# First self-attention with its values two steps behind the scores, and a reordered start of the first cross-attention

### What is the reference?

```python
x = x + _L0_xattn_ref(_layernorm(x), ctx_1024, ctx_1024, mask, Wq, bq, Wk, bk, Wv, bv, Wo, bo)
x = x + _L0_attn_ref(_layernorm(x), Wq, bq, Wk, bk)
...
def _L0_attn_ref(x, Wq, bq, Wk, bk):          # 16 heads of 8 columns, N = 32 rows
    q = (x @ Wq + bq).reshape(B, N, H, Dh).transpose(0, 2, 1, 3)
    k = (x @ Wk + bk).reshape(B, N, H, Dh).transpose(0, 2, 1, 3)
    v = k
    attn = jax.nn.softmax(jnp.einsum('bhnd,bhmd->bhnm', q, k) * C ** (-0.5), axis=-1)
    out = jnp.einsum('bhnm,bhmd->bhnd', attn, v)
    return out.transpose(0, 2, 1, 3).reshape(B, N, C)
```

### What was edited?

In the self-attention, the product with the values moves from one step behind the scores to two, and with it the division, the residual and the statistics (each one step later); the steps run to one more at the end. On TensorE the order of a step becomes scores, projections, values, transposes of the keys, transposes of the exponentials. On ScalarE the move of the turned exponentials goes from the first place of the step to the place just before the exponential. In the cross-attention's start, five of the eight statistics of the third quarter of x are taken before the wait for the identity matrix, and the dummy exponential that has its function table loaded goes from before the evictions of a_VBL to just before the loop over the batches.

```diff
--- before.py
+++ after.py
@@ -688,7 +688,6 @@
             nc.scalar.activation(LVT[:, :], b_vo[:, 0:B], ACT.Copy).then_inc(pre_ev, 1)
             act.wait_ge(var_ok, 1)
             nc.scalar.activation(rstd, var, ACT.Sqrt).then_inc(std, 1)
-            nc.scalar.activation(warm[:, 1:2], bias[:, 0:1], ACT.Exp)
             for c in range(4):
                 act.wait_ge(vbl_ps, c + 1)
                 nc.scalar.activation(VBL[:, 4 * c:4 * c + 4, :].rearrange("p h d -> p (h d)"), b_s[2 + c % 2][:, :],
@@ -703,6 +702,7 @@
                     act.wait_ge(q_ps, c)
                     nc.scalar.activation(QT[:, (c - 1) * 512:c * 512], b_s[(c - 1) % 2][:, :], ACT.Identity,
                                          bias=bias[:, 0:1]).then_inc(q_ev, 1)
+            nc.scalar.activation(warm[:, 1:2], bias[:, 0:1], ACT.Exp)
             run(act, step, 3)
 
         @block.vector
@@ -767,19 +767,20 @@
                 ins.then_inc(chain, 1)
                 dve.wait_ge(chain, n)
 
-            def row_stats(i):
+            def row_stats(i, first=0, end=8):
                 dve.wait_ge(x_in[i], 16)
-                for t in range(8 * i, 8 * i + 8):
+                for t in range(8 * i + first, 8 * i + end):
                     last = nc.vector.bn_stats(sh.stats[:, t:t + 1, :], sh.X[:, t:t + 1, :])
                 return last
 
             nc.vector.memset(warm[:, 2:3], 0.0).then_inc(warm_ok, 1)
             row_stats(0)
             row_stats(1)
+            row_stats(2, 0, 5)
             dve.wait_ge(ident_done, 1)
             nc.vector.tensor_reduce(sh.sixteenth[:, :], sh.ident[:, :].rearrange("p (h d) -> p h d", h=H),
                                     AX.X, ALU.add).then_inc(masks, 1)
-            row_stats(2)
+            row_stats(2, 5, 8)
             link(row_stats(3))
             stats = sh.stats
             link(nc.vector.tensor_tensor(total, stats[:, :, 1], stats[:, :, 4], ALU.add))
@@ -1388,7 +1389,7 @@
             with eng.Fori(2, NT // 2 - 1) as j:
                 for r in range(2):
                     step(Step(2 * j + r, r, NT))
-            for g in range(NT - 2, NT + 2):
+            for g in range(NT - 2, NT + 3):
                 step(Step(g, g % 2, NT))
 
         @block.tensor
@@ -1409,6 +1410,27 @@
                                                     Q[rows, par, b * SQ:(b + 1) * SQ], KP[rows, par, b, :, :],
                                                     start=True, stop=True, tile_position=(32 * hg, b * SQ))
                     last.then_inc(s_ps, 1)
+                if s.on(-2):
+                    wait(pe, q_ev, g + 2)
+                    wait(pe, k_ev, g + 2)
+                    rhs = sh.XNT[:, ds(P * (g + 2), P)]
+                    nc.tensor.matmul(b_qk[:, P:2 * P], wk_s[:, :], rhs, start=True, stop=True)
+                    nc.tensor.matmul(b_qk[:, 0:P], wq_s[:, :], rhs, start=True, stop=True).then_inc(qk_ps, 1)
+                if s.on(2):
+                    wait(pe, t_ev, g - 1)
+                    wait(pe, v_ok, g - 1)
+                    wait(pe, n_ok, g - 2)
+                    for hg in range(HG):
+                        for b in range(BPT):
+                            last = nc.tensor.matmul(b_o[b * SQ:(b + 1) * SQ, hg * GW:(hg + 1) * GW],
+                                                    ET[:, par, hg, b * SQ:(b + 1) * SQ], VB[:, par, b, hg, :],
+                                                    start=True, stop=True, tile_position=(0, b * SQ))
+                    last.then_inc(o_ps, 1)
+                if s.on(0):
+                    wait(pe, v_ok, g)
+                    for b in range(BPT):
+                        last = nc.tensor.transpose(b_v[:, b * D:(b + 1) * D], KP[:, par, b, :, :], sh.ident[:, :])
+                    last.then_inc(v_ps, 1)
                 if s.on(1):
                     wait(pe, e_ok, g)
                     wait(pe, t_ev, g - 1)
@@ -1416,27 +1438,6 @@
                         last = nc.tensor.transpose(b_t[:, hg * P:(hg + 1) * P], ES[:, 1 - par, hg, :, :],
                                                    sh.ident[:, :])
                     last.then_inc(t_ps, 1)
-                if s.on(-2):
-                    wait(pe, q_ev, g + 2)
-                    wait(pe, k_ev, g + 2)
-                    rhs = sh.XNT[:, ds(P * (g + 2), P)]
-                    nc.tensor.matmul(b_qk[:, P:2 * P], wk_s[:, :], rhs, start=True, stop=True)
-                    nc.tensor.matmul(b_qk[:, 0:P], wq_s[:, :], rhs, start=True, stop=True).then_inc(qk_ps, 1)
-                if s.on(0):
-                    wait(pe, v_ok, g)
-                    for b in range(BPT):
-                        last = nc.tensor.transpose(b_v[:, b * D:(b + 1) * D], KP[:, par, b, :, :], sh.ident[:, :])
-                    last.then_inc(v_ps, 1)
-                if s.on(1):
-                    wait(pe, t_ev, g)
-                    wait(pe, v_ok, g)
-                    wait(pe, n_ok, g - 1)
-                    for hg in range(HG):
-                        for b in range(BPT):
-                            last = nc.tensor.matmul(b_o[b * SQ:(b + 1) * SQ, hg * GW:(hg + 1) * GW],
-                                                    ET[:, 1 - par, hg, b * SQ:(b + 1) * SQ], VB[:, 1 - par, b, hg, :],
-                                                    start=True, stop=True, tile_position=(0, b * SQ))
-                    last.then_inc(o_ps, 1)
 
             run(pe, step)
 
@@ -1449,11 +1450,6 @@
 
             def step(s):
                 g, par = s.g, s.r
-                if s.on(1):
-                    wait(act, t_ps, g)
-                    wait(act, o_ps, g - 2)
-                    nc.scalar.activation(ET[:, 1 - par, :, :].rearrange("p a b -> p (a b)"), b_t[:, :], ACT.Copy
-                                         ).then_inc(t_ev, 1)
                 if s.on(-2):
                     wait(act, qk_ps, g + 3)
                     wait(act, kp_ok, g + 1)
@@ -1467,6 +1463,11 @@
                     wait(act, o_ps, g - 1)
                     nc.scalar.activation(VB[:, par, :, :, 0:SQ].rearrange("p b g d -> p (b g) d"),
                                          b_v[:, :].rearrange("p (c d) -> p c d", d=SQ), ACT.Copy).then_inc(v_ok, 1)
+                if s.on(1):
+                    wait(act, t_ps, g)
+                    wait(act, o_ps, g - 2)
+                    nc.scalar.activation(ET[:, 1 - par, :, :].rearrange("p a b -> p (a b)"), b_t[:, :], ACT.Copy
+                                         ).then_inc(t_ev, 1)
                 if s.on(0):
                     wait(act, d_ok, g + 1)
                     wait(act, t_ps, g - 1)
@@ -1508,9 +1509,9 @@
                     wait(dve, d_ok, g - 1)
                     nc.vector.tensor_reduce(mx[:, par, :].rearrange("p (g h) -> p g h", g=HG), scores, AX.X, ALU.max
                                             ).then_inc(m_ok, 1)
-                if s.on(2):
-                    wait(dve, n_ok, g - 1)
-                    nc.vector.tensor_tensor(sh.X[:, ds(g - 2, 1), :], sh.X[:, ds(g - 2, 1), :],
+                if s.on(3):
+                    wait(dve, n_ok, g - 2)
+                    nc.vector.tensor_tensor(sh.X[:, ds(g - 3, 1), :], sh.X[:, ds(g - 3, 1), :],
                                             ON[:, :, :, :].rearrange("p g h d -> p (g h d)").unsqueeze(1), ALU.add
                                             ).then_inc(x_ok, 1)
                 if s.on(0):
@@ -1519,15 +1520,15 @@
                     nc.vector.tensor_tensor(DS[:, par, :, :, :], scores,
                                             bcast(mx[:, par, :].rearrange("p (g h) -> p g h", g=HG), 3, SQ),
                                             ALU.subtract).then_inc(d_ok, 1)
-                if s.on(1):
-                    wait(dve, o_ps, g)
-                    wait(dve, n_ok, g - 1)
+                if s.on(2):
+                    wait(dve, o_ps, g - 1)
+                    wait(dve, n_ok, g - 2)
                     nc.vector.reciprocal(rden[:, :, :], o[:, :, SQ:GW]).then_inc(r_ok, 1)
+                if s.on(3):
+                    tile_stats(nc, dve, sh, g - 3, x_ok, g - 2)
                 if s.on(2):
-                    tile_stats(nc, dve, sh, g - 2, x_ok, g - 1)
-                if s.on(1):
-                    wait(dve, r_ok, g)
-                    wait(dve, x_ok, g - 1)
+                    wait(dve, r_ok, g - 1)
+                    wait(dve, x_ok, g - 2)
                     nc.vector.tensor_tensor(ON[:, :, :, :], o[:, :, 0:SQ].rearrange("p g (h d) -> p g h d", h=4),
                                             bcast(rden[:, :, :], 3, HD0), ALU.mult).then_inc(n_ok, 1)
 
```

### What does the profiler show before the change?

How to read it: one execution, slowest core, us unless ns; L and a number is a source line. 1 busy time by engine, 2 the same in 40 slices (tenths; PEclk the granted TensorE clock), 3 DMA queues, 4 the chain that set the end, 5 groups by cost and what they waited for, 6 DMA issues and landing times. The chain is left out here.

```text
span 2352.2 us, 78959 instructions
## 1 busy us (share of the span) xinstructions
PE 2040.3 (87%) x26570; PEld 1550.2 (66%) x26570; DVE 1609.9 (68%) x5584; ACT 1425.5 (61%) x3601; POOL 491.6 (21%) x1141
## 2 busy tenths in 40 slices
PE   7999999987789988999999999995565067799999
PEld 4777777766534677999999999994244034344454
DVE  6888888875664337887887887876988888532320
ACT  6999999976633225555555565554878587433321
POOL 3666666643205610000000000000000210000000
PEclk9999999998999999999999999997988556899999
DMA  4222222210106616466565565551000000100000
GB/s 114 82 80 83 79 79 79 80 51 1 29 1 149 142 39 149 108 126 126 109 126 125 110 127 123 111 120 47 0 1 0 0 3 3 51 5 9 4 4 14
DMA packets 260846, 158.11 MB, mean 67 GB/s; under 512 B 40816, under 2 KB 256768, under 8 KB 258304
## 3 DMA queue, kind: packets, MB, share of 16 engines
q1 hardware_dynamic: 259440, 156.26, 28.7%
q10 hardware_dynamic: 1296, 0.40, 0.1%
HBM read 135.34 MB, written 21.23 MB: 67 GB/s over the span
## 5 line engine op out<-in xcount | busy, mean ns | idle before, releaser
L1251 ACT ACTIVATE c_PR<-c_PR,c_nmx 128x257 f32<-128x257 f32 x512 | 252.8, 496 | 80.4 <-DVE c_nmx L1302 80.4
L1294 DVE CUSTOM_DVE_ANT_0 c_PR<-c_b,c_MB 128x257 f32<-128x257 f32 x512 | 215.4, 425 | 114.3 <-PE c_b L1176 110.8
L658 ACT ACTIVATE a_PR<-a_SM,a_nmx 128x257 f32<-128x257 f32 x512 | 253.4, 499 | 4.2 <-issue 3.3
L1187 PE MATMUL c_b<-c_PT,c_C 32*128 32x128 f32 x8192 | 241.1, 273 | 4.5 <-DVE c_PT L1315 2.4
L1187 PEld LDWEIGHTS c_b<-c_PT,c_C 32*128 32x128 f32 x8192 | 234.2, 188 | 9.0 <-issue 5.3
L726 DVE CUSTOM_DVE_ANT_0 a_SM<-a_bs,a_MB 128x257 f32<-128x257 f32 x512 | 188.2, 422 | 63.5 <-PE a_bs L509 41.7
L1176 PE MATMUL c_b<-c_cT,c_QP 128*128 128x257 f32 x1024 | 230.5, 383 | 0.8 <-ACT c_QP L1244 0.8
L1176 PEld LDWEIGHTS c_b<-c_cT,c_QP 128*128 128x128 f32 x1024 | 191.8, 190 | 31.0 <-issue 1.1
L1315 DVE STREAM_TRANSPOSE c_PT<-c_PR 128x256 f32<-128x256 f32 x512 | 181.3, 412 | 0.0
L1256 ACT ACTIVATE c_OT<-c_b 128x512 f32<-128x512 f32 x128 | 76.4, 597 | 170.3 <-PE c_b L1187 170.2
L1144 POOL TENSOR_TENSOR c_XL<-quarter,c_PR 128x16 f32<-128x16 f32 x128 | 27.6, 216 | 652.6 <-DVE c_PR L1310 652.6
(11 more groups left out here) (500 smaller groups left out, 4679.3 us busy)
## 6 DMA issues: line engine op xcount, KB each, us to landing
c_C<-in_ctx_dram SPq DMA_DIRECT2D x512, 128.0 KB, 3.1
a_C<-in_ctx_dram SPq DMA_DIRECT2D x128, 128.0 KB, 2.2
ctxT_dram<-a_cT SPq DMA_DIRECT2D x128, 128.0 KB, 2.0
f_RWB<-f_rw_dram SPq DMA_DIRECT2D x32, 512.0 KB, 9.9
c_cT<-ctxT_dram SPq DMA_DIRECT2D x128, 128.0 KB, 3.2
a_MK<-in_mask_Bx1xSxS_bk_dram SPq DMA_DIRECT2D x128, 32.1 KB, 1.9
X<-in_x_dram SPq DMA_DIRECT2D x4, 512.0 KB, 8.6
g_h<-in_L_ffn_h_w_dram SPq DMA_DIRECT2D x2, 1024.0 KB, 6.9
```

The costliest lines, as they stand in the source:

```text
L658: nc.scalar.activation(PR[:, 1 - par, hg, :], SM[:, 1 - par, hg, :], ACT.Exp, bias=nmx[:, 1 - par, hg:hg + 1], accum_out=den[:, 1 - par, h ...
L1187: last = nc.tensor.matmul(banks[:, h, 0:P], C[rows, b, kb, :], PT[rows, b, kb, :, :], start=(kb == 0), stop=(kb == NKB - 1), tile_position ...
L1251: nc.scalar.activation(PR[:, b, hg, :], PR[:, b, hg, :], ACT.Exp, bias=nmx[:, b, hg:hg + 1], scale=SCALE, accum_out=den[:, b, hg:hg + 1]). ...
L1294: nc.vector.tensor_tensor_reduce(PR[:, b, hg, :], banks[:, hg, 0:SK], MB[:, :], 1.0, NEG1, ALU.add, ALU.max, mx[:, b, hg:hg + 1]).then_inc ...
```

### What were the times without the change?

| | us |
|---|---|
| median of 3 runs | 2354.4 (2346.88 to 2354.85) |
| the profiled execution's own time | 2353.99 |
| its span in the trace | 2352.2 |
| PE busy | 2040.3 (87%) |
| DVE busy | 1609.9 (68%) |
| ACT busy | 1425.5 (61%) |
| GpSimd (POOL) busy | 491.6 (21%) |

### Did it help?

New time over old: 0.9945, so faster.

The changed kernel takes 2338.45 us (2337.18 to 2342.15, 4 runs) against 2352.9 us before (2346.88 to 2354.85, 4 runs): 14.45 us less, a ratio of 0.9945 with a 95% interval of 0.9933 to 0.9956. A second measurement on another occasion, with the kernel before beside it again, gave 0.9951 (0.9935 to 0.9968).

The account below looks back on a forecast made before the run. The prediction took a ring through ScalarE and TensorE in the self-attention to bound the kernel. Savings of 12.9 us from its steps and 0.5 us at the start gave 2354.4 - 13.4 = 2341 us, range 2334.5 to 2347.

Parts of the forecast that it names:

- What bounded the kernel before: Self-attention: a ring through ScalarE and TensorE sets the pace, 3.00 us between exponentials, with ScalarE idle 0.90 us before b_ET.
- That order and lag open it: Self-attention: other moves before b_ET and transposes last on TensorE fill the 0.90 us wait, saving 0.46 us a step.
- The strongest way to the other side: Self-attention: in-order queues make b_VB, then b_ET, wait for late key transposes; 0.4 us more a step, 2367 us; slower 0.05.
- The next limit: Self-attention after the change: the scores' single buffer, 2.35 us, plus 0.19 for the loop's return, 2.54 us a step.
- The number of steps and the ends: Self-attention: 28 of 32 steps gain, first and last ones less; the extra end step adds only instructions, the drain unchanged.
- The kernel's start: Cross-attention's start: the later table load no longer delays the first eviction by 1.4 us; counted as 0.5 us gained.
- the sum: Whole kernel: 13.4 us saved from 2354.4, giving 2341 us; chance of faster by over 0.5% 0.6.
- main term: Self-attention's steps: 0.46 us saved on each of 28 steps, 12.9 us in all.

### Why was the prediction right, and which of its steps were not?

The main cause of the gain is that the self-attention's step fell from 2.95 to 2.54 us, because ScalarE's waiting for the turned exponentials, 0.90 and 0.75 us by turns, got other work in it. Over the 29 steps from the third tile's scores to the last that is 11.9 us of the 14.4 that the trace gains by the end of this block. With the self-attention's change alone, without the edits at the kernel's start, the kernel took 2339.46 us against 2351.18 before.

**What bounded the kernel before: right.** The prediction said that a ring set the step: exponential, its transposes on TensorE, the move of them on ScalarE, two projections and the values' operand on ScalarE, next exponential. After the change the move has no idle time ahead of it and the step is shorter, while all engines have the same busy time. The size was read from one of two kinds of step, though: exponentials are 2.92 and 3.00 us apart by turns (they begin at 584.88, 587.80 and 590.80), and the 29 steps take 2.95 on average.

**That order and lag open it: right for both together.** The prediction took them as one. Each half alone is slower than the kernel before: the lag of two steps with the old order 2363.49 us, the new order with the old lag 2367.66 us. With the order alone, TensorE stands 0.89 us in each step for the move that its own transposes have just released; the lag takes that wait away. With the lag alone, the two slots of the values' operand make it wait for the product at the end of TensorE's step, and the ring grows to 3.25 us; the order, with the product ahead of the transposes, takes that away.

**The strongest way to the other side: not what happened, but its mechanism was real.** The prediction feared that in-order queues would make a longer ring, with the values' operand waiting for the transposes of the keys, and 2367 us. In the changed kernel that operand does wait 0.28 to 0.36 us for them, which costs nothing: the exponential behind it ends at 585.17, and the transposes that need it begin at 586.00, behind TensorE's other work. The two halves alone are such longer rings, at 2363 and 2368 us.

**The next limit: not the one that was named, and the number came out by luck.** The prediction put the new step at 2.54 us, as 2.35 for the ring of the scores' one buffer (scores, maximum, subtraction, next scores) and 0.19 for half of the loop's turn on TensorE. The step is 2.54 us, but of other parts. From maximum to maximum the steps are 2.43 us and, over the turn of the loop, 2.59 to 2.76. In the first kind the ring adds up to 2.43 too (0.69 to the maximum, 0.80, 0.68, and 0.26 to the next scores, for which the prediction had estimated 0.1); the turn is worth about 0.10 a step and not 0.19, an estimate from these steps. That the ring isn't what holds the step was shown by a run: with the residual's addition moved behind the subtraction, which makes the ring 0.08 us shorter, the first kind of step stayed at 2.43 to 2.44 us, the mean step fell by 0.015, and the time was 2340.15 us against 2340.17 of the changed kernel beside it.

What the trace shows as the limit is TensorE going from product to product without a gap. It has no idle time in 50 us of the middle of the block, where before it was busy 49.16 of 60, and a step is 0.43 to 0.58 us for the scores, 0.64 for the projections, 0.39 for the values, 0.50 and 0.53 for the two sets of transposes, 2.50 to 2.65 us in all. (Its weight loads, a row of their own, do stand still for about 0.2 us ahead of the scores and of the projections, with no releaser named.) That this work is the limit is read from the trace; no run took any of it away. Part of it is new. In the kernel before, the projections took 0.44 us to the next product (589.06 to 589.50):

```profile
589.06 0.39 PE L1423 MATMUL b_bqk<-b_XNT,b_wk 128*128 x2
...
589.28 0.39 PE L1424 MATMUL b_bqk<-b_XNT,b_wq 128*128 x2
...
589.50 0.60 PE L1428 MATMUL b_bv<-ident,b_KP 128*128 128x128 f32 x4
```

There they stood between full-size products; now the scores and the values' product, in tiles of 32x32 and 128x32, stand on either side, and they take 0.20 us more a step. With small tiles on one side only, in two of the runs, it was 0.55. The Trainium skill ("TensorEngine Tiling (Array Packing)", section Key Properties) says that a change of the tiling mode drains TensorE; the new order goes from small tiles to full-size work and back twice a step, where it was once, and the trace agrees in direction. That the 0.20 us are this drain was not shown.

**The number of steps and the ends: a term mis-sized.** The prediction gave 0.46 us to 28 of 32 steps, 12.9 us, and counted the first ones as gaining less. The 29 steps from the third tile on gained 0.41 each, 11.9 us, and the two steps ahead of them gained 2.2 us (7.46 to 5.27 us from the first scores to the third). The granted TensorE clock differed there too. The windows view of 540 to 546 us (the stretch's length, then busy us and instructions of PE, PEld, DVE, ACT and POOL, then the granted clock, third from the end) shows, of the kernel before:

```profile
540.00:546.00 6.00, 5.46 (x83) 4.34 (x83) 2.41 (x4) 3.30 (x8) 1.56 (x3) 0.50 0.00 0
```

of the changed kernel:

```profile
540.00:546.00 6.00, 5.71 (x154) 4.26 (x154) 3.51 (x7) 4.96 (x13) 2.49 (x3) 0.88 0.01 3
```

That is the lower level (1.2 GHz) throughout before, and mostly the higher (2.4 GHz) after. In a second trace of the changed kernel the clock was 0.75 there, and 0.64 in the 12 us ahead of it, as in the kernel before; the maxima of the first and third tile were still 5.18 us apart. The share of the clock and that of the order weren't separated. The end of the block, from its last scores to the next block's first statistic, grew by 0.4 us where nothing was counted.

**The kernel's start: no gain seen, and small.** The prediction counted 0.5 us for the later table load and the earlier statistics. The first eviction does begin about 1 us sooner, but TensorE's own product behind it is what the following projection waits for: that projection begins at 21.40 to 22.52 us in five traces with the new start, at 21.89 to 22.05 in three with the old. With the old start put back, 2339.46 us, the time can't be told from the changed kernel's 2338.45 and 2340.17, and the self-attention's first projections begin at 533.76 to 534.92 us with the new start and at 533.95 to 534.40 with the old.

So the sum, 2341 us for 2338.45, holds by its main term, and is that near by luck: the main term is 11.9 us where 12.9 was counted, the first steps gave 2.2 us where nothing was, the end took 0.4 back, and the start's 0.5 can't be seen.

### What carries over to other kernels?

In a pipeline of in-order engines, look for the ring: the instruction on which an engine stands idle although all engines have slack, followed back to that same engine. Opening it takes an order in which each engine has other work between giving something away and needing the answer, and buffers and lags that allow that order; here either of them alone made the kernel 12 to 16 us slower than it had been, and one product moved ahead of the projections gave back 10 of the 13 us gained. After such a change name the next limit by a run that shortens it, since a sum that agrees doesn't show which wait it was.

### What was not expected of the hardware?

In the three kernels whose step on TensorE ends with the values' product, 0.32 to 0.39 us of issue appear where the loop turns, in every second step (before: 0.33 to 0.38; in the new order without the lag: 0.35 to 0.39, with steps of 3.24 to 3.30 and 3.82 to 3.92 us by turns; with the lag in the old order: 0.32 to 0.38). In the five traces of kernels whose step ends with the transposes of the exponentials no such row appears, but for one at the loop's first turn in two of them (0.31 and 0.41): in the changed kernel these and the next scores are 0.53 to 0.56 us apart in both steps of the loop. TensorE's waiting alone doesn't bring the issue out, as with the values' product put right behind the scores TensorE waits 0.46 to 0.54 us in every step and no such row appears; which of the differences does wasn't tried. Nor is the turn free where no row shows it: in the changed kernel it takes 0.77 to 0.93 us from the scores to their maximum right behind the turn, and 0.67 to 0.69 in the other steps of the loop and in the last two, behind the loop. The Trainium skill ("Advanced Engine Details and Errata", section Control Flow Timing) has about 108 ns for a compare and branch; the 0.32 to 0.39 us seen here is about three times that or more and holds whatever else stands at the loop's turn.
